# Moving the scaling of four softmax row sums from VectorE to ScalarE

### What is the reference?

```python
q = proj(Wq, bq) * scale; k = proj(Wk, bk); v = proj(Wv, bv)
q = apply_rotary(pos, q); k = apply_rotary(pos, k)
sim = jnp.einsum('bhid,bhjd->bhij', q, k)
sim = jnp.where(causal, -jnp.finfo(sim.dtype).max, sim)
attn = jax.nn.softmax(sim, axis=-1)
out = jnp.einsum('bhij,bhjd->bhid', attn, v)
...
x = _layernorm(x + _L0_attn_ref(x, Wq, bq, Wk, bk, Wv, bv, Wo, bo), axis=-1)
x = _layernorm(x + _L0_ffn_ref(x, w_gate, w_up, w_down, s_gate, s_up, s_down), axis=-1)
```

### Which lines change?

In rows 4 to 7 ScalarE waits for its own exponential and sum, multiplies the sum by 1/UP into `sum_down` and signals that with a new semaphore; VectorE waits for it and takes only the reciprocal. Rows 0 to 3 keep both instructions on VectorE.

```diff
@@ softmax(n, s), ScalarE
                 nc.scalar.activation(row_psum(n, s)[:, 0:cols], p_row[:, k % 2, 0:cols], ACT.Exp,
                                      bias=neg_max[:, s:s + 1], scale=-1.0,
                                      accum_out=row_sum[:, s:s + 1]).then_inc(exped, 1)
+                if s >= 4:
+                    act.wait_ge(exped, n_scored(n, s))
+                    nc.scalar.activation(sum_down[:, s:s + 1], row_sum[:, s:s + 1], ACT.Copy, scale=1.0 / UP
+                                         ).then_inc(act_down, 1)
@@ reciprocal(n, s), VectorE
-                dve.wait_ge(exped, n_scored(n, s))
-                nc.vector.tensor_scalar(sum_down[:, s:s + 1], row_sum[:, s:s + 1], 1.0 / UP, None, ALU.mult
-                                        ).then_inc(summed_down, 1)
-                dve.wait_ge(summed_down, n_scored(n, s))
+                steps = [i for i in range(8) if (lambda s: s >= 4)(i)]
+                if s >= 4:
+                    dve.wait_ge(act_down, len(steps) * n + steps.index(s) + 1)
+                else:
+                    dve.wait_ge(exped, n_scored(n, s))
+                    nc.vector.tensor_scalar(sum_down[:, s:s + 1], row_sum[:, s:s + 1], 1.0 / UP, None, ALU.mult
+                                            ).then_inc(summed_down, 1)
+                    dve.wait_ge(summed_down, (8 - len(steps)) * n + s + 1 - sum(i < s for i in steps))
                 nc.vector.reciprocal(recip[:, s:s + 1], sum_down[:, s:s + 1]).then_inc(recip_ok, 1)
```

More of the change, by code:

```diff
@@ L216, in layer @@
         sem(n) for n in ("maxed", "low", "cos_done", "rot_done", "v_lo", "recip_ok", "added"))
-    xmaxed, w_abs, weighed, bounded, scaled, summed_down = (
-        sem(n) for n in ("xmaxed", "w_abs", "weighed", "bounded", "scaled", "summed_down"))
+    xmaxed, w_abs, weighed, bounded, scaled, summed_down, act_down = (
+        sem(n) for n in ("xmaxed", "w_abs", "weighed", "bounded", "scaled", "summed_down", "act_down"))
     turned_in = [sem(f"turned{i}") for i in range(3)]
```

### What does the profiler show before the change?

How to read it: one execution, slowest core, us unless ns; L and a number is a source line. 1 busy time by engine, 2 the same in 40 slices (tenths; PEclk the granted TensorE clock), 3 DMA queues, 4 the chain that set the end, 5 groups by cost and what they waited for, 6 DMA issues and landing times. The chain is left out here.

```text
span 1838.1 us, 34107 instructions
## 1 busy us (share of the span) xinstructions
PE 1661.6 (90%) x10508; PEld 1062.2 (58%) x10508; DVE 1556.7 (85%) x3734; ACT 1397.9 (76%) x2514; POOL 1411.7 (77%) x1331
## 2 busy tenths in 40 slices
PE   5799898898999999999999999989999999889997
PEld 3355555454555555555555555555555555468886
DVE  7799999998888888888888888888888888867886
ACT  4688778778888888888888888788888888754443
POOL 4888888788878888888888887898888887724554
PEclk9899999999999999999999999999999999999999
DMA  3666767657666676667666666676676876640001
GB/s 115 135 125 134 138 150 136 137 98 153 133 126 124 125 142 123 118 132 145 127 123 125 135 137 124 117 148 125 117 124 120 171 144 122 105 104 13 24 24 35
DMA packets 645027, 218.43 MB, mean 119 GB/s; under 512 B 610544, under 2 KB 617200, under 8 KB 644720
## 3 DMA queue, kind: packets, MB, share of 16 engines
q1 hardware_dynamic: 620784, 174.30, 50.7%
q10 hardware_dynamic: 24064, 41.95, 8.1%
HBM read 48.40 MB, written 16.78 MB: 35 GB/s over the span
## 5 line engine op out<-in xcount | busy, mean ns | idle before, releaser
L1223 DVE SCALAR_TENSOR_TENSOR planes<-S,recip,planes 128x128 f16<-128x128 f32 (+7 forms) x512 | 417.3, 815 | 130.6 <-ACT planes L883 129.9
L883 ACT ACTIVATE planes<-S,recip 128x128 f16<-128x128 f32 (+7 forms) x512 | 378.7, 740 | 155.3 <-DVE recip L1284 140.2
L874 ACT ACTIVATE S<-p_row,neg_max 128x128 f32<-128x128 f32 (+7 forms) x512 | 381.1, 744 | 131.1 <-DVE neg_max L1213 130.1
L548 POOL TENSOR_TENSOR swap<-swap,sin_t 128x512 f32<-128x512 f32 x256 | 326.3, 1275 | 169.4 <-ACT swap L896 169.4
L1213 DVE CUSTOM_DVE_ANT_0 p_row<-S,mask_row,to_score 128x128 f32<-128x128 f32 (+7 forms) x512 | 416.9, 814 | 11.1 <-PE S L1533 8.9
L542 POOL TENSOR_TENSOR rot<-rot,swap 128x512 f32<-128x512 f32 x252 | 320.1, 1270 | 68.4 <-DVE rot L1273 64.1
L896 ACT ACTIVATE swap<-S,bqx 64x512 f32<-64x512 f32 x512 | 349.6, 683 | 21.1 <-PE S L1554 8.3
L1472 PE MATMUL O<-PT,VA 128*128 128x512 f16 (+3 forms) x1152 | 216.2, 329 | 58.3 <-issue 41.8
L1472 PE MATMUL O<-PT,VB 128*128 128x512 f16 (+3 forms) x1152 | 214.7, 327 | 58.8 <-issue 41.5
L1533 PE MATMUL S<-QKA 128*128 128x512 f16 (+4 forms) x1152 | 231.7, 329 | 5.6 <-DVE planes L1223 3.5
L1533 PE MATMUL S<-QKB 128*128 128x512 f16 (+4 forms) x1152 | 229.8, 327 | 4.9 <-POOL QKB L586 2.7
(11 more groups left out here) (209 smaller groups left out, 2724.0 us busy)
## 6 DMA issues: line engine op xcount, KB each, us to landing
PT<-planes SPq DMA_TRANSPOSE x512, 3.4
WA<-w_d ACTq DMA_DIRECT2D x24, 256.0 KB, 3.7
WB<-w_d ACTq DMA_DIRECT2D x24, 256.0 KB, 2.7
attn_d<-resid ACTq DMA_DIRECT2D x16, 256.0 KB, 2.6
x_raw<-in_x_cols SPq DMA_DIRECT2D x12, 256.0 KB, 3.7
WVA<-wv_d ACTq DMA_DIRECT2D x12, 256.0 KB, 2.7
resid<-in_x_rows ACTq DMA_DIRECT2D x12, 256.0 KB, 4.0
WVB<-wv_d ACTq DMA_DIRECT2D x12, 256.0 KB, 2.7
```

The source lines that it names most:

```text
L548: nc.gpsimd.tensor_tensor(swap[:, c, :], swap[:, c, :], sin_t[:, half], ALU.mult).then_inc(sin_done, 1)
L874: nc.scalar.activation(row_psum(n, s)[:, 0:cols], p_row[:, k % 2, 0:cols], ACT.Exp, bias=neg_max[:, s:s + 1], scale=-1.0, accum_out=row_su ...
L883: nc.scalar.activation(row_halves(n, s)[:, 0], row_psum(n, s)[:, 0:cols].rearrange("p (j q) -> p j q", q=P), ACT.Copy, scale=recip[:, s:s ...
L1223: nc.vector.scalar_tensor_tensor(halves_of[:, 1], row_psum(n, s)[:, 0:cols].rearrange("p (j q) -> p j q", q=P), recip[:, s:s + 1], halves_ ...
```

### How fast was the old version?

| | |
|---|---|
| median of 3 runs | 1843.8 us |
| profiled execution, its time and its span | 1839.86 us, 1838.1 us |
| busy in the span: TensorE / VectorE / ScalarE / GpSimd | 90% / 85% / 76% / 77% |
| granted TensorE clock, mean | 0.993 |
| busy between 900 and 1200 us: TensorE / VectorE / ScalarE / GpSimd | 278.11 / 257.79 / 249.54 / 244.77 us |
| from 300 to 1500 us: ScalarE's scaling L883 waits for the reciprocal L1284 | 108.9 us, 193 times |
| from 300 to 1500 us: VectorE's low half L1223 waits for ScalarE's scaling L883 | 106.9 us, 201 times |
| from 300 to 1500 us: ScalarE's exponential L874 waits for the row maximum L1213 | 86.2 us, 129 times |
| from 300 to 1500 us: VectorE's row maximum L1213 waits for TensorE's scores | 4.9 us, 19 times |

### Faster or slower?

Run time went up by 0.89%.

The change made the kernel slower: 1859.6 us (median of 4 runs, 1859.2 to 1860.14) against 1843.6 us, a ratio of 1.0089 with a 95% interval of 1.0071 to 1.0107. The profiled execution has a span of 1857.4 us, 19.3 us more than before. VectorE has 31 us less to do, ScalarE 52 us more.

What follows compares the result with a forecast made beforehand. The VectorE-ScalarE hand-over was taken to bound each head. Row 4 (-0.18), row 7 (-0.10) and rows 5 and 6 (2 x 0.05) gave -0.18 us, times 64 about -11 us; shaded a little, 1835 us, range 1822 to 1849.

Steps and rivals of the forecast that it cites:

- The hand-over between VectorE and ScalarE sets the pace of a head: Attention stage: the chain from row maximum to low half, not any single engine, sets the 24 us of a head.
- The copy takes about 0.20 us and adds 0.05 us where the exponential is last (rows 5 and 6): Rows 5 and 6: ScalarE's one-column scaling at 0.20 us replaces VectorE's 144 ns instruction, lengthening the chain 0.05 us per row.
- The forecast's subtraction, 0.20 - 0.14: Rows 5 and 6: ScalarE's scaling time less VectorE's removed instruction, in us, given as 0.05 us of chain growth.
- In row 4 VectorE is late and the whole 0.18 us is won: Row 4: ScalarE idles 0.80 us, VectorE is about 0.4 us late, so its full 0.18 us saving counts.
- The 4.9 us of waits for scores in 1200 us: Attention stage, 300 to 1500 us: VectorE's total wait for scores, taken to show that it hardly ever waits for them.
- In row 7 about 0.10 us is won: Row 7: ScalarE idles 0.57 us, VectorE is 0.15 us late, so about 0.10 us of its saving counts.
- ScalarE's added work falls into its idle times, with as many hand-overs as before: Rows 4 to 7: ScalarE's idle 0.40 to 0.80 us per row absorbs the 0.20 us scaling; the chain gains no hand-over.
- It ends slower if the copy takes 0.30 us: Slower case, chance 0.15: rows 5 and 6 lose 0.16 us each, row 7 wins nothing; +0.14 us a head, 1853 us.
- The net of -0.18 us per head: Rows 4 to 7 summed: -0.18 - 0.10 + 2 x 0.05 us per head, times 64 heads about -11 us.

### Why was the prediction wrong?

The forecast was a gain, 0.18 us less per head and 1835 us in all; the kernel took 1859.6 us against 1843.6.

The main cause: a wait that ScalarE now does for its own result stands ahead of DMA issues that used to run beside the exponential. In 22 odd heads (17 to 59) two weight loads left the shadow of the exponential of row 6, where they had taken 0.33 and 0.37 us to issue, and came to lie between its sum and the scaling of that row, where they take 0.33 and 0.51 us; the time from the sum to that scaling went from 0.42 to 1.17 us, and the regular odd head from 22.71 to 23.50 us. The 23 odd heads from 17 to 61 are 16.6 us longer together, and the kernel's median 16.0 us. With the two loads moved ahead of the wait, and every copy kept, the kernel took 1842.5 us instead of 1859.6; with row 6 alone put back on VectorE it took 1838.2 us; with only the wait added to the kernel before, and no copy, the row that follows came 0.64 us later in odd heads and the kernel took 1870.5 us, some 12 us more than these delays explain; those 12 us stay open.

Step by step:

- *The hand-over between VectorE and ScalarE sets the pace of a head.* Right but for one place, row 4 of odd heads (below): ScalarE's delay in row 6 came out as a longer odd head, VectorE's savings in rows 4 and 7 as a shorter even one.
- *The copy takes about 0.20 us and adds 0.05 us where the exponential is last (rows 5 and 6).* Right: 203 ns, and the intervals behind these rows grew by 0.02 to 0.05 us (2.69 to 2.74 us where it is seen clearest). The forecast's subtraction, 0.20 - 0.14, gives 0.06 and not 0.05; at two rows a head the slip is worth about 1 us and changes nothing.
- *In row 4 VectorE is late and the whole 0.18 us is won.* Half right. Even heads won 0.25 us (3.62 to 3.37). Odd heads won nothing (2.66 to 2.69): there VectorE waits next for TensorE's scores of row 5, and the reciprocal that came earlier only made that wait longer, 0.42 us instead of 0.20 us in the heads compared. The 4.9 us of waits for scores in 1200 us looked small as a sum, but it lay just where the gain was booked.
- *In row 7 about 0.10 us is won.* Right in its place: 3.82 to 3.71 us in even heads. But the next interval, the first of the odd head that follows, gave most of it back (2.10 to 2.18 us). ScalarE issues another load in step 7, 0.33 us, which also moved from the exponential's side behind the copy; ScalarE's scaling of row 7 then started 0.54 us behind the sum instead of 0.57, although the reciprocal was done 0.43 us behind it instead of 0.54. That this load holds the scaling back is read from the order in the trace; no run moved it.
- *ScalarE's added work falls into its idle times, with as many hand-overs as before.* This is the step that failed. The 203 ns did fit. What was left out, and so put at nothing, is what the profile does not count as busy: ScalarE's "idle" 0.42 us ahead of row 6 was idle because the loads had been issued during the exponential. The wait for its own sum took this cover away: row 6 of an odd head was booked at a loss of 0.05 us, and ScalarE's scaling of it came 0.75 us later behind the sum (1.17 us instead of 0.42), which made the interval behind the next row 3.87 us instead of 3.27.
- *It ends slower if the copy takes 0.30 us.* The direction was allowed for (a chance of 0.15), but for another reason: the copy took what was expected, and what stood behind it in program order took the time.

The net of -0.18 us per head was found in even heads, where no load stands in step 6 (24.79 to 24.60 us). It was not found in odd ones even with the loads out of the way: with the two loads moved ahead of the wait they take 22.79 us, 0.08 us more than before. So this order is no faster than the kernel before (ratio 0.9999), and only with row 6 left on VectorE is there a gain, 0.36%.

The rest of the 19.3 us between the two profiled spans lies ahead of head 16 (2.2 us with the setup) and behind head 61 (2.7 us). No run took these apart.

### What carries over to other kernels?

A wait of an engine for its own result can cost more than the wait's length: what stands behind it in program order, here two DMA issues, loses the cover of the running instruction. Before moving small work to another engine, list what that engine issues between the instruction waited for and the next one that matters, for every kind of step, also what the profile does not count as busy; put the issues ahead of the wait. Where a gain is booked because an engine is late, look at what it waits for next.

### What was not expected of the hardware?

- In these traces a DMA issue goes past a running activation, but not past a waiting one. Before, the first load started 0.08 us after the exponential had started (992.65 against 992.57), though ScalarE had been waiting 0.87 us for that start; after, it started 0.09 us after the copy (1003.37 against 1003.28). The Trainium skill, "Perfetto Trace Analysis", section on the DVE / Act engine instruction, lets the sequencer decode the next instruction as soon as a waiting one has been pushed into the wait queue. By that the loads could have gone out while the copy waited; the trace has them behind it, and the measurement decides here. Each load has a wait of its own ahead of it in ScalarE's program (for the buffer that it fills), and no run took that wait out.
- The same load (WO, the second of the two) took longer to issue in its new place: 0.51 us instead of 0.37 us (medians of 24), and 0.59 us, up to 2.12 us, with only ScalarE's wait added to the kernel before. Before, it was over just ahead of the next transpose that SyncE issues; after, it began some 0.77 us into one (transpose issues take 1.17 us or more). The Trainium skill, "Perfetto Trace Analysis", section on the HWDGE DMA instruction, has such an issue wait for the lock of the shared descriptor generator and counts that wait into its reported time. The longer issues could be that wait. But the first load of each pair, issued 0.33 us into the same transpose issue, still took 0.33 us, and so did WO in heads 61 and 63, where it stands alone and starts at that point. No run separated the two queues.
- TensorE's granted clock was 1.00 from 600 to 1300 us in the kernel before. With only ScalarE's wait added to that kernel it was 0.98 there, and in one stretch of 4 us it was 0.57, most of it at 1.2 GHz instead of 2.4. TensorE had stood idle for 2.00 us just ahead of that stretch. But it had stood idle for 2.00 us at 840 us in the same run, and for 1.95 us at the same place before, and the clock stayed at 1.00 both times. So the length of the stall does not tell why the clock fell. That the falls make up most of the 12 us which this run took beyond the delays of its loads is a reading of the trace and was not tried.
